# Rotation partners by SBUF to SBUF transfer in place of products with exchanged weights

**Trace summary.** One profiled execution on the slowest core, in us unless ns is written; L12 is line 12 of the kernel. 1 busy time (PEld: TensorE's weight loads), 2 busy tenths in 40 slices (PEclk: granted clock), 3 DMA queues, 4 the chain that ended last, 5 costly groups with the idle time before them and its releaser, 6 DMA issues.

```text
span 2697.8 us, 46691 instructions
## 1 busy us (share of the span) xinstructions
PE 2337.9 (87%) x16808; PEld 1407.7 (52%) x16808; DVE 1799.1 (67%) x4851; ACT 1761.8 (65%) x3535; POOL 723.6 (27%) x731
## 2 busy tenths in 40 slices
PE   2578899889988899899898898988998889988897
PEld 1244555456554556545555465545655455554654
DVE  3476667856867568666677667685686756865484
ACT  3376657856777557776577666785667755775764
POOL 2000253003620136102450035400362013600362
PEclk9588989989989899989999899998999989999999
DMA  4763312533133421442205322153313342142000
GB/s 164 324 212 146 134 63 79 176 137 137 44 129 126 176 123 51 147 154 118 122 32 192 147 119 83 68 186 137 137 44 129 126 176 118 47 150 78 1 5 5
DMA packets 101046, 319.99 MB, mean 119 GB/s; under 512 B 6984, under 2 KB 16848, under 8 KB 84176
## 3 DMA queue, kind: packets, MB, share of 16 engines
q1 hardware_dynamic: 100816, 317.01, 31.3%
HBM read 147.12 MB, written 169.87 MB: 117 GB/s over the span
## 4 chain that ended last, share of the span: by engine, by line
PE 60%; ACT 16%; DVE 12%; issue 7%; POOL 0%; DVEq 0%; ACTq 0%
PE ps L1476 6%; PE ps L1391 6%; PE ps L1566 5%; PE ps L1478 5%; PE ps L1477 5%; PE ps L1514 5%; PE ps L1552 4%; PE ps L1404 4%; ACT v L800 3%; DVE ps L1036 3%; PE ps L519 2%; PE ps L524 2%; PE ps L474 2%; ACT pt L953 2%; PE ps L1577 2%
## 5 line engine op out<-in xcount | busy, mean ns | idle before, releaser
L800 ACT ACTIVATE v<-ps,mx 128x512 f32<-128x512 f32 x416 | 277.5, 691 | 93.4 <-DVE mx L1036 91.8
L1391 PE MATMUL ps<-k_ident,v 128*128 128x128 f32 x1664 | 252.7, 299 | 39.7 <-ACT v L800 14.8
L757 POOL TENSOR_TENSOR pt<-pt 128x512 f16<-128x512 f32 x128 | 150.3, 1175 | 489.5 <-ACT pt L953 489.2
L1391 PEld LDWEIGHTS ps<-k_ident,v 128*128 128x128 f32 x1664 | 200.6, 152 | 154.0 <-ACT v L800 57.5
L872 ACT ACTIVATE pt<-pt,mn 128x128 f32<-128x128 f32 (+3 forms) x512 | 279.6, 550 | 0.0
L1149 DVE CUSTOM_DVE_ANT_0 pt<-ps,k_mask_s 128x128 f32<-128x128 f32 (+3 forms) x512 | 236.6, 484 | 46.7 <-PE ps L1514 37.7
L1036 DVE CUSTOM_DVE_ANT_0 ps<-ps,work 128x512 f32<-128x512 f32 x352 | 235.2, 713 | 39.1 <-PE ps L1377 39.1
L1552 PE MATMUL ps<-k_ident,pt 128*128 128x128 f32 x1280 | 215.3, 284 | 30.9 <-ACT ext L886 30.8
L736 POOL TENSOR_TENSOR work<-work 128x512 f32<-128x512 f32 x128 | 162.9, 1273 | 263.0 <-DVE work L1139 182.3
L730 POOL TENSOR_SCALAR pt<-pt,inv 128x128 f32<-128x128 f32 (+1 forms) x256 | 199.0, 790 | 120.0 <-DVE inv L1158 119.4
L950 ACT ACTIVATE pt<-ps,k_m_b 128x512 f16<-128x512 f32 x256 | 177.0, 691 | 76.9 <-PE ps L1478 76.9
(11 more groups left out here) (230 smaller groups left out, 5598.7 us busy)
## 6 DMA issues: line engine op xcount, KB each, us to landing
work<-spill SPq DMA_DIRECT2D x88, 1024.0 KB, 5.1
spill<-ext SPq DMA_DIRECT2D x64, 1280.0 KB, 4.5
spill<-v SPq DMA_DIRECT2D x32, 1280.0 KB, 4.5
spill<-work SPq DMA_DIRECT2D x32, 1280.0 KB, 4.4
ext<-spill SPq DMA_DIRECT2D x40, 1024.0 KB, 5.0
pt<-in_m_w SPq DMA_DIRECT2D x2, 2048.0 KB, 14.1
xin<-in_x SPq DMA_DIRECT2D x8, 256.0 KB, 2.8
out<-xo SPq DMA_DIRECT2D x8, 256.0 KB, 4.9
```

The lines of the kernel that those rows point to most:

```text
L800: act.activation(score_rows(h)[:, i, :], bank((i + 2) % 4), ACT.Exp, bias=mx[:, h % 2, i, 0:1], scale=-1.0).then_inc(sem["a_exp_act"], 1)
L1391: last = pe.transpose(bank(4 + j % 2)[:, blk(i)], score_rows(h)[:, i, blk(j)], ident[:])
```

**Starting point.**

| | before |
|---|---|
| median of 3 runs | 2696.09 us |
| the profiled execution's own time | 2699.8 us |
| span of the profile | 2697.8 us |
| PE busy | 2337.9 us (87%) |
| DVE busy | 1799.1 us (67%) |
| ACT busy | 1761.8 us (65%) |
| POOL busy | 723.6 us (27%) |
| chain that ended last | PE 60%, ACT 16%, DVE 12%, issue 7% |
| mean granted clock of TensorE | 0.921 |

**Task.**

```python
def apply_rope(x):
    ...
    x1, x2 = (x[..., 0::2], x[..., 1::2])
    rot = jnp.stack([x1 * cos - x2 * sin, x1 * sin + x2 * cos], axis=-1)
    return rot.reshape(x.shape)
...
q = split_heads(x @ Wq)
k = split_heads(x @ Wk)
v = split_heads(x @ Wv)
q = apply_rope(q)
k = apply_rope(k)
sim = jnp.einsum('bid,bjd->bij', q, k) * scale
sim = jnp.where(causal[None], sim, -jnp.inf)
attn = jax.nn.softmax(sim, axis=-1)
out = jnp.einsum('bij,bjd->bid', attn, v)
...
return out @ Wo + bo
```

**Change tried.** The exchanged weights and their products go. A round is now three passes over all 512 tokens into bank 4. VectorE makes of it the product with the sines first (already signed for the partner) and the one with the cosines second; two transfers from SBUF to SBUF on the sync engine's queue, 64 partitions of 2 KB each, carry the first to the neighbouring partitions (`twin`), and GpSimd adds after both. The rounds run seven steps ahead instead of six. The writes of heads 14 and 15 to the spill tensor are issued on the same queue behind the transfers of rounds 3 and 5. TensorE's ramp portions, downward products, transposes and products with the values stand in a different order within a step.

```diff
-SPLIT = ("c_wq", "c_wqs", "c_wk", "c_wks", "c_wv", "m_w1", "m_w2")
+WRITTEN = {3: 14, 5: 15}
+SPLIT = ("c_wq", "c_wk", "c_wv", "m_w1", "m_w2")
...
+        twin = work[:, S:3 * S].rearrange("p (a s) -> p a s", s=S)
-        ta = work[:, 5 * S:9 * S].rearrange("p (r f t s) -> p r f t s", r=2, f=2, t=2)
+        ta = work[:, 5 * S:9 * S].rearrange("p (r t s) -> p r t s", r=2, t=2)
...
+        def c_swap(sp, b, r):
+
+            if r >= 2:
+                sp.wait_ge(*after(b, "c_sum_pool", r - 2))
+            sp.wait_ge(*after(b, "c_turn_dve", 2 * r))
+            for odd in range(2):
+                sp.dma_start(twin[odd:P:2, r % 2, :], ta[1 - odd:P:2, r % 2, 0, :]).then_inc(swapped[r % 2], 16)
...
-                        for h in range(AH_):
+                        for h in range(AH_ - 2):
                             a_write(sp, b, h, LETTERS)
+                    for r in range(CH):
+                        c_swap(sp, b, r)
+                        if r in WRITTEN and b + 1 < B:
+                            a_write(sp, b, WRITTEN[r], LETTERS)
...
                 def c_sum(r):
                     pool.wait_ge(*after(b, "c_turn_dve", 2 * r + 1))
+                    pool.wait_ge(swapped[r % 2], 32 * (CH // 2 * b + r // 2 + 1))
                     if r >= 2:
                         pool.wait_ge(*after(b, "c_lo_pool", r - 2))
-                    pool.tensor_tensor(a32[:, r % 2, :].rearrange("p (f s) -> p f s", f=2), ta[:, r % 2, :, 0, :],
-                                       ta[:, r % 2, :, 1, :], ALU.add).then_inc(sem["c_sum_pool"], 1)
+                    pool.tensor_tensor(a32[:, r % 2, :], ta[:, r % 2, 1, :], twin[:, r % 2, :], ALU.add).then_inc(sem["c_sum_pool"], 1)
...
-                def c_turn(r, f):
+                def c_turn(r, t):
...
-                    dve.wait_ge(*after(b, "c_w_pe", 2 * r + f))
+                    dve.wait_ge(*after(b, "c_w_pe", r))
...
-                        dve.tensor_tensor(ta[:, r % 2, f, :, :], src, k["c_turn"][:, f, :, :], ALU.mult
+                        dve.tensor_tensor(ta[:, r % 2, t, :], bank(4), k["c_turn"][:, t, :], ALU.mult
...
-                    for s_ in range(-6, CH + 1):
-                        r, h, t = s_ + 6, s_ + 2, s_ - 1
+                    for s_ in range(-7, CH + 1):
+                        r, h, t = s_ + 7, s_ + 2, s_ - 1
...
-                def c_w(r, f):
-
-                    if r or f:
-                        pe.wait_ge(*after(b, "c_turn_dve", 2 * r + f - 1))
-                    for t, w in enumerate((("c_wq", "c_wqs"), ("c_wk", "c_wks"))[r % 2]):
-                        last = three(bank(4)[:, half_of(t)], half_pair(w, blk(r // 2)), (xh[:, half_of(f)], xl[:, half_of(f)]))
+                def c_w(r):
+
+                    if r:
+                        pe.wait_ge(*after(b, "c_turn_dve", 2 * r - 1))
+                    last = three(bank(4), half_pair(("c_wq", "c_wk")[r % 2], blk(r // 2)), (xh, xl))
                     last.then_inc(sem["c_w_pe"], 1)
...
                         if r < CH:
-                            c_w(r, 0)
+                            c_w(r)
                         if -5 < s_ < 0:
                             c_v(2 * s_ + 8)
                         if 0 <= t < CH:
                             c_transpose(t, 0)
+                        if 0 <= t < CH:
                             c_transpose(t, 1)
+                        if -5 < s_ < 0:
+                            c_v(2 * s_ + 9)
+                        if 0 <= c < NC_:
+                            c_values(c, u)
+                        if 0 <= c < NC_:
+                            c_values(c, u + 1)
+                        if 0 <= t < CH:
+                            c_transpose(t, 2)
+                        if 0 <= t < CH:
+                            c_transpose(t, 3)
                         if 2 * r < RAMP:
-                            fill("r%d" % (2 * r))
-                        if b and 2 * r in DOWN:
-                            routed_down(pe, b - 1, DOWN.index(2 * r))
-                        if r < CH:
-                            c_w(r, 1)
+                            fill("r%d" % (2 * r + 0))
+                        if b and 2 * r + 0 in DOWN:
+                            routed_down(pe, b - 1, DOWN.index(2 * r + 0))
                         if 2 * r < RAMP:
                             fill("r%d" % (2 * r + 1))
```

More of the change, by code:

```diff
@@ L198 @@
     "m_lo_dve": 16, "m_lo_pool": 16, "xh_act": 2, "xl_dve": 2, "m_down_pe": 8, "m_x_dve": 32, "c_v_pe": 8, "c_v_act": 4,
-    "c_v_dve": 4, "c_xb_dve": 1, "c_w_pe": 32, "c_turn_dve": 32, "c_sum_pool": 16, "c_hi_act": 16, "c_lo_pool": 16,
+    "c_v_dve": 4, "c_xb_dve": 1, "c_w_pe": 16, "c_turn_dve": 32, "c_sum_pool": 16, "c_hi_act": 16, "c_lo_pool": 16,
     "c_s_pe": 64, "c_min_dve": 64, "c_exp_act": 64, "c_inv_dve": 16, "c_scale_pool": 32, "c_scale_act": 16,
@@ L223, in build @@
         sem = {name: ctx.enter_context(nc.semaphore(name)) for name in SIGNALS}
+        swapped = tuple(ctx.enter_context(nc.semaphore("c_swapped_%d" % u)) for u in range(2))
         x_loaded = ctx.enter_context(nc.semaphore("x_loaded"))
@@ L358, in build @@
         eflat = ext[:].rearrange("p u m -> p (u m)")
-        staged = {"c_wq": eflat[:, 0:CH * CDH], "c_wqs": eflat[:, CH * CDH:2 * CH * CDH],
-                  "c_wk": q32[:, 0:2, :].rearrange("p a s -> p (a s)"), "c_wks": ta[:, 1, :, :, :].rearrange("p f t s -> p (f t s)"),
+        staged = {"c_wq": eflat[:, 0:CH * CDH], "c_wk": q32[:, 0:2, :].rearrange("p a s -> p (a s)"),
                   "c_wv": v[:, 0, :],
                   "m_w1": flat[:, 0:E * F], "m_w2": flat[:, E * F:2 * E * F]}
-        loaded = {name: (narrow_loaded, 16 * 5) for name in staged}
+        loaded = {name: (narrow_loaded, 16 * 3) for name in staged}
         loaded["m_w1"], loaded["m_w2"] = (up_loaded, 16), (down_loaded, 16)
@@ L1126, in c_v @@
                     dve.tensor_copy(v[:, w // 2, (w % 2) * S:(w % 2 + 1) * S], bank(VALUES[w % 2])).then_inc(sem["c_v_dve"], 1)
-                def c_turn(r, f):
-                    if r == 0 and f == 0 and b + 1 < B:
+                def c_turn(r, t):
+                    if r == 0 and t == 0 and b + 1 < B:
                         dve.wait_ge(written[3], WRITES * b + 16 * SLOT.count(3))
-                    dve.wait_ge(*after(b, "c_w_pe", 2 * r + f))
+                    dve.wait_ge(*after(b, "c_w_pe", r))
                     if r >= 2:
                         dve.wait_ge(*after(b, "c_sum_pool", r - 2))
-                    src = bank(4).rearrange("p (t s) -> p t s", t=2)
                     if r % 2:
-                        dve.tensor_tensor(ta[:, r % 2, f, :, :], src, k["c_turn"][:, f, :, :], ALU.mult
+                        dve.tensor_tensor(ta[:, r % 2, t, :], bank(4), k["c_turn"][:, t, :], ALU.mult
                                           ).then_inc(sem["c_turn_dve"], 1)
                     else:
-                        dve.scalar_tensor_tensor(out=ta[:, r % 2, f, :, :], in0=src, scalar=-C_SCALE, in1=k["c_turn"][:, f, :, :],
+                        dve.scalar_tensor_tensor(out=ta[:, r % 2, t, :], in0=bank(4), scalar=-C_SCALE, in1=k["c_turn"][:, t, :],
                                                  op0=ALU.mult, op1=ALU.mult).then_inc(sem["c_turn_dve"], 1)
@@ L1705, in _ @@
                     pe.wait_ge(*after(b, "xl_dve", 1))
-                    for s_ in range(-6, CH + 4):
-                        r, t = s_ + 6, s_ - 1
+                    for s_ in range(-7, CH + 4):
+                        r, t = s_ + 7, s_ - 1
                         c, u = (s_ - 3) // 2, 2 * ((s_ - 3) % 2)
@@ L1727, in _ @@
                             routed_down(pe, b - 1, DOWN.index(2 * r + 1))
[L1728 to L1736, removed]
                         if s_ >= 5 and s_ % 2:
@@ L1760, in split16 @@
     return hi, (t - hi.astype(np.float64)).astype(np.float16)
-def turn_table(cos, sin):
-    return np.stack([cos.reshape(P, 2, HS), sin.reshape(P, 2, HS)], 2).astype(np.float32)
 def constants():
@@ L1793, in constants @@
     ang = j[None, :] * inv.astype(np.float64)[fc // 2][:, None]
-    c["c_turn"] = turn_table(np.cos(ang), np.where(fc % 2 == 0, -1.0, 1.0)[:, None] * np.sin(ang))
+    c["c_turn"] = np.stack([np.where(fc % 2 == 0, 1.0, -1.0)[:, None] * np.sin(ang), np.cos(ang)], 1).astype(np.float32)
     return c
@@ L1811, in rows @@
         return np.broadcast_to(vec.reshape(1, D), (P, D))
-    def swap(w):
-        return np.flip(w.reshape(w.shape[0], -1, 2), 2).reshape(w.shape)
     a = {}
@@ L1835, in layout @@
     a["c_wq"], a["c_wk"], a["c_wv"] = v["L1_attn_Wq"], v["L1_attn_Wk"], v["L1_attn_Wv"]
-    a["c_wqs"], a["c_wks"] = swap(v["L1_attn_Wq"]), swap(v["L1_attn_Wk"])
     a["c_wo"] = v["L1_attn_Wo"].reshape(NC_, P, D).transpose(1, 0, 2)
```

**Effect.** Run time went down by 1.1%.

The changed kernel takes 2665.78 us (median of 4 runs, 2665.36 to 2668.00) against 2697.36 us before (median of 4). The ratio is 0.9885, 95% interval 0.9868 to 0.9902: 31.6 us faster.

The account below looks back on a forecast made before the run. TensorE was taken to bound the stage. Steady steps and ramp together save 5.5 to 6 us a sequence, about 45 us, plus some 3 us at the start: 2696 - 48 = 2648 us, range 2618 to 2682 us.

Parts of the forecast that it names:

- TensorE bounds the stage: In the rotation's stage, TensorE was taken as the limit: busy 38.91 of 40 us in steady steps, 36.57 in the ramp.
- VectorE and GpSimd keep all their work: In steady steps, VectorE, 88% busy, caps shrinkage at 12%; 0.35 us for each of nine steps, 3 us a sequence.
- the ramp gives 3 us a sequence: In each ramp: 4 to 5 us of 5 to 6 removed, less 1 to 2 us for its added step and waiting sums.
- The start, some 3 us for two weights fewer: At the kernel's start: some 3 us saved for the weights no longer loaded and split.
- The strongest way to the slower side: Transfers taking 4.5 us hold up GpSimd and VectorE: 13 us a sequence lost against 11 saved, 2712 us; slower: chance 0.08.

**Why the prediction was right in direction and two thirds of its size.**

The main cause of the 31.6 us: half of the rotation's products left TensorE, and the transposes of column block 2 moved behind the products with the values. Neither does it alone. The new order alone in the kernel before took 2684.3 us, 14 us less than its 2698.4. The change with the old order took 2699.5 us, no gain. Both took 2665.8 us. The stage alone, from the first rotation product to the layer's final addition and summed over the eight sequences, says the same without the clock of the other stages: 8.5 us less with the order alone, 5.5 us more with the change and the old order, 36.9 us less with both. (The code outside the stage, which is the same, took 8.3 us more, at lower granted clocks, and the start gave 3.3 us.) The change also brought the transfers and the rounds one step earlier on TensorE and VectorE. The transfers taken out left the stage at 989.7 against 988.2 us; the earlier rounds were not tried alone. In the kernel before, the second half of each round stood between two groups of transposes and covered the 0.4 to 0.8 us in which ScalarE empties a bank. Taking it away turned work into waiting: these waits rose from 30.8 to 68.7 us over the run, and fell to 10.1 us once the products with the values stood there.

**The time: 2648 us was forecast, 2665.8 measured**, within the range of 2618 to 2682 us. That it came so near is in good part luck. The forecast had 3 us a sequence from the nine steps and 3 from the ramp. Over the run the nine steps lost 0.5 us and the ramps gave 8.6, 8 us together in place of some 45, and 28.6 us came from the stretches behind the tenth reciprocal, for which it had nothing.

**That TensorE bounds the stage: right.** It was busy for 38.91 of 40 us in steady steps, and with both products kept, moving VectorE's scaling out of GpSimd's way, so that it took 0.41 us, changed nothing (2684.1 against 2684.3 us, the stage 1017.2 against 1016.6 us).

**That VectorE and GpSimd keep all their work, so that each of nine steps shrinks by 0.35 us, 3 us a sequence: the step that failed.** The nine steps did not shrink, 46.86 to 47.35 us. VectorE's instructions stayed the same, but one of them grew. The scaling of a head's third row block, in these nine steps of sequence 4, first before and then changed (line, form, count, busy us and mean ns, idle time):

```profile
L1163 DVE TENSOR_SCALAR pt<-pt,inv 128x384 f32<-128x384 f32 x9 | 6.3, 700 | 0.0
```

```profile
L1176 DVE TENSOR_SCALAR pt<-pt,inv 128x384 f32<-128x384 f32 x9 | 9.7, 1073 | 0.0
```

Nine times 0.37 us is 3.4 us, as much as the forecast's 3 us. It is one of two losses here; the other is a stall and clock dip in the second of the nine steps, 1.9 us, told below. The last six of the nine steps fell from 33.6 to 31.2 us together even so, and the first three grew by 2.8 us. In the changed kernel's trace, VectorE's row and then GpSimd's row of one step show what the instruction met (start, us):

```profile
705.18 0.68 DVE L1149 TENSOR_TENSOR work<-ps,k_c_turn 128x512 f32<-128x512 f32 x1
705.78 1.35 DVE L1176 TENSOR_SCALAR pt<-pt,inv 128x384 f32<-128x384 f32 x1
707.05 0.54 DVE L1184 COPY ext<-ps 128x384 f32<-128x384 f32 x1
```

```profile
704.29 1.50 POOL L744 TENSOR_SCALAR pt<-pt,inv 128x128 f32<-128x128 f32 x2 [1.20 <-DVE inv L1171]
705.76 1.16 POOL L755 TENSOR_TENSOR pt<-work,pt 128x512 f16<-128x512 f32 x1
706.88 1.39 POOL L751 TENSOR_TENSOR work<-work 128x512 f32<-128x512 f32 x1
```

GpSimd's making of the low half starts 0.02 us ahead of the scaling and ends at 706.92; the scaling, which takes 0.41 us undisturbed, ends at 707.13. GpSimd's sum, started behind it, took 1.39 us instead of 1.27. VectorE has no idle time in such a step of 5.17 us. The Trainium skill, "SBUF — State Buffer", section "Who interferes with whom", says that VectorE in a two-port mode, which `tensor_scalar` can enter, and GpSimd lock a shared pair of ports for a whole instruction, and that the other blocks. By that rule, the trace agrees: the scaling ends 0.21 us after the low half, and not 0.41 us after its own start. So it is in all 80 cases of the changed kernel in which a `tensor_tensor` of GpSimd was under way when the scaling started: it ended 0.21 to 0.22 us after that instruction, and took up to 1.38 us. For GpSimd's `tensor_scalar` the measurement differs from the rule: in 24 cases one of 128x256 had been under way for some 0.36 us and ran for 0.66 us more, and the scaling took 0.41 to 0.42 us beside it.

Moving the scaling to the end of the step, where GpSimd stood idle, shortened the nine steps from 47.35 to 44.94 us and took the changed kernel from 2665.8 to 2636.9 us, of which some 20 us are the nine steps' and the rest lies in code that is the same. That shows the loss. The 44.94 us are 1.9 us less than before, less than the forecast's 3. The difference is the second of the nine steps, which still took 6.54 us against 4.79 before; the last six had fallen from 33.6 to 29.8 us, by more than the forecast's 0.35 us each. What bounds the last four, at 5.07 to 5.38 us, was not tried.

**That the ramp gives 3 us a sequence, after 1 to 2 us for waits behind the spill writes: a gain three times too big.** It gave 0.9 us (28.73 to 27.83). The reason named for a loss was also wrong. The first sum of a ramp did wait for its transfers, and started 3.4 to 5.1 us after the first rotation product, against 1.4 us in the kernel without any; but the ramp took 27.72 us there too. What the rows show is the clock. These are windows of 3 us from the first rotation product of sequence 4, the kernel before and then the changed one (us, busy time of PE, PEld, DVE, ACT and POOL, granted clock, DMA share, GB/s):

```profile
1307.80:1310.80 3.00, 3.00 (x14) 2.41 (x13) 0.69 (x1) 0.60 (x1) 0.00 (x0) 0.50 0.54 221
1310.80:1313.80 3.00, 3.00 (x24) 2.09 (x23) 1.09 (x2) 1.00 (x2) 1.26 (x1) 0.97 0.00 0
1313.80:1316.80 3.00, 3.00 (x27) 2.55 (x27) 0.98 (x2) 1.31 (x3) 1.73 (x2) 1.00 0.00 0
```

```profile
1289.70:1292.70 3.00, 3.00 (x14) 2.10 (x12) 1.29 (x2) 0.60 (x1) 0.00 (x0) 0.50 0.79 307
1292.70:1295.70 3.00, 3.00 (x11) 2.03 (x11) 0.00 (x0) 0.60 (x1) 0.85 (x1) 0.50 0.03 8
1295.70:1298.70 3.00, 3.00 (x20) 2.11 (x20) 1.29 (x2) 1.71 (x3) 1.57 (x2) 0.83 0.18 69
```

The clock stayed at 0.50, the lower level of 1.2 GHz, for some 7 us instead of 3, with TensorE busy all the time in both. Some 3.8 us more at half rate are 1.9 us of work at the full one, about what is missing. The ramps bear this out: in the run without transfers the ramp of sequence 4, at a mean granted clock of 0.91, took 26.80 us, and that of sequence 5, at 0.88, took 27.79 us. Why the clock rose later is not shown.

**A cost that the forecast did not have: a stall of TensorE with a clock dip behind it, together 1.9 us a sequence.** The step from the second to the third reciprocal took 6.72 us against 4.79. Windows of the changed kernel:

```profile
1317.70:1320.70 3.00, 0.12 (x1) 0.09 (x1) 3.00 (x8) 2.93 (x9) 2.86 (x4) 0.98 0.09 26
1320.70:1323.70 3.00, 2.75 (x13) 1.03 (x13) 2.06 (x9) 1.73 (x4) 2.79 (x4) 0.50 0.20 75
1323.70:1326.70 3.00, 2.95 (x12) 1.97 (x10) 2.08 (x5) 1.00 (x4) 2.19 (x2) 0.50 0.01 3
```

TensorE had nothing to do for 3.1 us and then ran for about 6 us at half rate. The wait is for the low half of round 5, which on GpSimd stands behind the scaling of head 0, as it did before; but before, TensorE had the second half of a round to compute there. Making the rounds one step earlier on GpSimd and ScalarE too brought this step down to 5.53 us, but lengthened the ramp by 5.7 us and the kernel to 2713.6 us, so the wait is not to be had back in that way. The Trainium skill, "TensorE: Matmul & The Clock Gate", section "What's actually happening", says that "the default state is throttled, and activity releases the throttle". By that rule, the trace agrees: a window with 0.12 us of work in 3 us stands ahead of the fall from 0.98 to 0.50. It does not tell the two ramps above apart, in which TensorE was busy throughout.

**A gain that the forecast did not have: 4.1 us a sequence behind the ninth step, about half of it the clock's.** The stretch from the tenth to the last reciprocal fell by 2.2 us, of which the new order alone gives 1.2 (29.94 to 28.73 us) and the round that now lies a step earlier about 1.0 (the step behind the tenth reciprocal 5.72 to 4.75 us; this round was not moved alone). The last stretch fell by 1.9 us, with the granted clock at 1.00 instead of 0.93; with the order alone it did not fall. Most of these 1.9 us are the clock's: the kernel before, with the new order and the scaling last, ran the same stretch in 22.25 to 22.27 us in the sequences at 1.00.

**The start, some 3 us for two weights fewer: right.** The first rotation product starts 3.25 us earlier. That mark scatters (337.4 to 343.3 us in the kernels with the weights left out), but the first statistics of the first sequence, right behind the loads, start at 34.0 to 35.3 us in those five and at 37.3 to 37.9 us in the three with the weights.

**The strongest way to the slower side**, transfers that land in 4.5 us and hold up GpSimd in every step: it did not happen. They landed in 2.0 us in the median, and taking them out changed the medians of neither ramp nor steps between the first and last sequence.

**What to carry to other kernels.**

Before work is taken off the busiest engine, look at what stands on both sides of it in program order: if it covers the time in which another engine empties a buffer, it must be replaced by other independent work, or the time comes back as a wait. Then look at when the instructions of VectorE and GpSimd will fall once the step is shorter: an instruction's length read from a trace holds only for the neighbours that it had there, and its smallest and largest time (here 0.41 and 1.38 us) tell whether it was disturbed. A loop that is moved a step ahead on some engines and not on others makes a new order between them, which has to be tried in both ways.

**What the runs showed of the hardware.**

- VectorE's `tensor_scalar` of 128x384 float32 in SBUF took 0.41 us with GpSimd idle, up to 1.38 us in the changed kernel behind a running GpSimd `tensor_tensor`, whose end it outlasted by 0.21 us in 80 cases of 80, and 0.41 to 0.42 us beside a GpSimd `tensor_scalar` that had been running for 0.36 us. The profile shows the held-up instruction as busy all the time, with no idle time before it; GpSimd's own 128x512 sum went from 1.27 to up to 1.40 us.
- A transfer of 64 partitions of 2 KB between SBUF partitions landed in 2.0 us in the median, and in up to 4.7 us when it was issued 2 us behind a spill write on the same queue.
- Three microseconds without matmuls were followed by about 6 us at half the clock. Elsewhere the same code took 186.3 us a sequence at a granted clock of 0.95 and 192.6 us at 0.90, which over eight sequences is enough to hide or feign a gain of 10 or 20 us in the total.
